# 68 picked columns for attention rows, one matmul for an image sum, full row tiles out of PSUM

### What does this kernel compute?

```python
tokens = concat([cls, patches @ W_map.T + b_map]) + positions          # 197 x 192
x = (tokens - mean(tokens)) / sqrt(var(tokens) + eps) * ln_w + ln_b    # over the whole image
h = tokens + attention(x, Wq, Wk, Wv)                                  # per head, softmax
n = layernorm(h)
h = h + attention(n @ w_attn + b_attn) @ w_proj + b_proj
n = layernorm(h)
f = relu(n @ W1.T + b1) @ W2.T + b2
h = h + layernorm(f @ Wo.T) * gamma + beta
```

### What does the change do?

Four things are changed.

- The attention rows: each of the 24 transposes of a unit (128 moving columns) is a matmul with a constant `pick` of 68 columns, which passes the 64 value columns of four heads and one sum column for each head. The stationary operand is the same.
- The image sum: one matmul over both row tiles with 4 moving columns stands in place of two that accumulate, with 2 each. VectorE adds the two tiles' parts with a reduction, and the subtraction and the added eps, which followed at once, are operations of their own behind a wait.
- In the embedding, the values, the projection and the last layer, the second row tile has 128 stationary columns instead of 69. The 59 extra ones are rows of the next image, or zeros.
- So one operation, 128 x 384, takes an image's rows out of PSUM where two of 128 x 192 and 69 x 192 did (values, `down`, `tok_next`, `h2`).

```diff
+PICK = 4 * DH + 4
...
-        xin = sb("xin", [P, IMGS, CH, S])
+        xin_flat = sb("xin", [P, IMGS * CH * S + PAD])
...
-                    k, count = B.job("var")
-                    pool.wait_ge(read[k], count)
+                    pool.wait_ge(varimg_done, i + 3)
...
-                nc.scalar.copy(down[0:ROWS[0], 2 * b, :], work[k][0:ROWS[0], 0:D])
-                nc.scalar.copy(down[0:ROWS[1], 2 * b + 1, :],
-                               work[k][0:ROWS[1], D:2 * D]).then_inc(read[k], 1)
+                nc.scalar.copy(down[:, 2 * b:2 * b + 2, :].rearrange("p t d -> p (t d)"),
+                               work[k][:, 0:2 * D]).then_inc(read[k], 1)
...
-                    for T in range(2):
-                        R = ROWS[T]
-                        last = nc.scalar.copy(
-                            val[s][0:R, 2 * b + T, :, 0:DH],
-                            work[k][0:R, T * D:(T + 1) * D].rearrange("p (h d) -> p h d", h=HEADS))
-                    last.then_inc(read[k], 1)
+                    nc.scalar.copy(
+                        val[s][:, 2 * b:2 * b + 2, :, 0:DH].rearrange("p t h d -> p (t h) d"),
+                        work[k][:, 0:2 * D].rearrange("p (h d) -> p h d", d=DH)).then_inc(read[k], 1)
...
-                    nc.vector.reciprocal(rden[0:R, T::2, heads], sums(T)[:, :, :, DH]).then_inc(rden_done[s], 1)
+                    nc.vector.reciprocal(rden[0:R, T::2, heads], sums(T)[:, :, 4 * DH:PICK]).then_inc(rden_done[s], 1)
...
-                    nc.vector.tensor_copy(mean_img[:], work[k][:, 0:IMGS])
-                    nc.vector.tensor_tensor(dev_img[:], mv_img[:, :, :, 0],
-                                            work[k][:, 0:IMGS].unsqueeze(1).broadcast_to((P, 2, IMGS)),
-                                            ALU.subtract).then_inc(read[k], 1)
+                    nc.vector.tensor_reduce(mean_img[:], work[k][:, 0:2 * IMGS].rearrange("p (t b) -> p b t", t=2),
+                                            AX.X, ALU.add).then_inc(read[k], 1)
+                    dve.wait_ge(read[k], count)
+                    for T, R in enumerate(ROWS):
+                        nc.vector.tensor_tensor(dev_img[0:R, T, :], mv_img[0:R, T, :, 0], mean_img[0:R, :],
+                                                ALU.subtract).then_inc(dev_done, 1)
...
-                    nc.vector.tensor_scalar(var_img[:], work[k][:, 0:IMGS], LN_EPS, None,
-                                            ALU.add).then_inc(read[k], 1)
+                    nc.vector.tensor_reduce(var_sum[:], work[k][:, 0:2 * IMGS].rearrange("p (t b) -> p b t", t=2),
+                                            AX.X, ALU.add).then_inc(read[k], 1)
+                    dve.wait_ge(read[k], count)
+                    nc.vector.tensor_scalar(var_img[:], var_sum[:], LN_EPS, None, ALU.add).then_inc(varimg_done, 1)
...
-                for T in range(2):
-                    R = ROWS[T]
-                    last = nc.vector.tensor_tensor(dst[0:R, 2 * b + T, :], work[k][0:R, T * D:(T + 1) * D],
-                                                   other(2 * b + T, T, R), ALU.add)
-                last.then_inc(read[k], 1)
+                nc.vector.tensor_tensor(dst[:, 2 * b:2 * b + 2, :],
+                                        work[k][:, 0:2 * D].rearrange("p (t d) -> p t d", t=2),
+                                        other, ALU.add).then_inc(read[k], 1)
...
-                    last = nc.tensor.transpose(ps[0:R, n * P:(n + 1) * P], attT[:, four, b, COLS[T]], ident)
+                    last = nc.tensor.matmul(ps[0:R, n * PICK:(n + 1) * PICK], attT[:, four, b, COLS[T]], pick,
+                                            start=True, stop=True)
...
+            def whole_tile(at, T):
+
+                return slice(at + T * P, at + (T + 1) * P)
...
-                            last = nc.tensor.matmul(ps[0:ROWS[T], T * D:(T + 1) * D],
-                                                    xT_[half][:, b, COLS[T]], w[half],
+                            last = nc.tensor.matmul(ps[:, T * D:(T + 1) * D],
+                                                    xT_[half][:, whole_tile(b * S, T)], w[half],
...
-                            last = nc.tensor.matmul(ps[0:ROWS[T], T * D + c0:T * D + c1],
-                                                    xT[0][half][:, b, COLS[T]],
+                            last = nc.tensor.matmul(ps[:, T * D + c0:T * D + c1],
+                                                    xT[0][half][:, whole_tile(b * S, T)],
...
-                for T in range(2):
-                    last = nc.tensor.matmul(ps[:, 0:IMGS], avg[0:ROWS[T], :], rhs(T),
-                                            start=T == 0, stop=T == 1)
-                last.then_inc(full[k], 1)
+                nc.tensor.matmul(ps[:, 0:2 * IMGS], avg, rhs, start=True, stop=True).then_inc(full[k], 1)
...
-                            last = nc.tensor.matmul(ps[0:ROWS[T], T * D:(T + 1) * D],
-                                                    xin[:, b, ch, COLS[T]], wm[:, ch, :],
+                            last = nc.tensor.matmul(ps[:, T * D:(T + 1) * D],
+                                                    xin_flat[:, whole_tile((b * CH + ch) * S, T)], wm[:, ch, :],
```

More of the change, by code:

```diff
@@ L47 @@
 COLS = [slice(0, P), slice(P, S)]
+PAD = 2 * P - S
 NT = 2 * IMGS
@@ L63 @@
           ("wv2", 2 * D), ("wp", 2 * D), ("w1", 2 * INNER), ("w2", 2 * INNER), ("wo", 2 * D),
-          ("b2", 2 * P), ("bv1", D), ("gam", D), ("bet", D), ("ident", P), ("avg", P)]
+          ("b2", 2 * P), ("bv1", D), ("gam", D), ("bet", D), ("ident", P), ("avg", P), ("pick", PICK)]
 CONST = {}
@@ L194, in vit_tower @@
         value_w, proj_w, up_w = [c("wv1", 2), c("wv2", 2)], c("wp", 2), c("w1", 2)
-        ident, avg = c("ident"), c("avg")
+        ident, avg, pick = c("ident"), c("avg"), c("pick")
         pos_bias = sb("pos_bias", [P, 2, D])
@@ L198, in vit_tower @@
         down_b = sb("down_b", [P, D])
-        xin = sb("xin", [P, IMGS, CH, S])
+        xin_flat = sb("xin", [P, IMGS * CH * S + PAD])
+        xin = xin_flat[:, 0:IMGS * CH * S].rearrange("p (b c s) -> p b c s", b=IMGS, c=CH)
         tok_next = sb("tok_next", [P, NT, D])
@@ L209, in vit_tower @@
         mean_img = sb("mean_img", [P, IMGS])
+        var_sum = sb("var_sum", [P, IMGS])
         var_img = sb("var_img", [P, IMGS])
@@ L214, in vit_tower @@
         xw = xl = sb("xw_xl", [P, NT, D])
-        xT = [[sb(f"xT{s}{k}", [P, IMGS, S]) for k in "AB"] for s in (1, 2)]
-        aT = [sb(f"aT{k}", [P, IMGS, S]) for k in "AB"]
-        fT = [sb(f"fT{k}", [P, IMGS, S]) for k in "AB"]
+        xT = [[sb(f"xT{s}{k}", [P, W + PAD]) for k in "AB"] for s in (1, 2)]
+        aT = [sb(f"aT{k}", [P, W + PAD]) for k in "AB"]
+        fT = [sb(f"fT{k}", [P, W]) for k in "AB"]
         parts = [sb(f"parts{s}", [P, 3, PARTS, W], BF16) for s in (1, 2)]
@@ L247, in vit_tower @@
         h2b = sb("h2b", [P, NT, D])
-        hid = sb("hid", [P, IMGS, S])
+        hid = sb("hid", [P, W + PAD])
         down = sb("down", [P, NT, D])
@@ L284, in vit_tower @@
         bst1_done, mvimg_done = sem("bst1_done"), sem("mvimg_done")
-        sq_done, e_done = sem("sq_done"), sem("e_done")
+        dev_done, sq_done, e_done = sem("dev_done"), sem("sq_done"), sem("e_done")
+        varimg_done = sem("varimg_done")
         rstdimg_done = sem("rstdimg_done")
@@ L312, in load_x @@
             def load_x(u):
-                sp.dma_start(xin[:].rearrange("p b c s -> p (b c s)"),
+                sp.dma_start(xin_flat[:, 0:IMGS * CH * S],
                              x[u].rearrange("p b c s -> p (b c s)") if isinstance(u, int)
@@ L560, in evacuate @@
                     act.wait_ge(full[k], n)
-                    nc.scalar.copy(dst[half][0:rows, :, :].rearrange("p b s -> p (b s)"),
-                                   work[k][0:rows, 0:W]).then_inc(read[k], 1)
+                    nc.scalar.copy(dst[half][0:rows, 0:W], work[k][0:rows, 0:W]).then_inc(read[k], 1)
             def body(B):
@@ L613, in body @@
                     act.wait_ge(full[k], n)
-                    nc.scalar.activation(hid[:].rearrange("p b s -> p (b s)"), work[k][:, 0:W],
+                    nc.scalar.activation(hid[:, 0:W], work[k][:, 0:W],
                                          ACT.Relu).then_inc(read[k], 1)
@@ L625, in _ @@
                 nc.vector.memset(val[s][:, :, :, DH:2 * DH], 1.0)
+            for t in (xT[0][0], xT[1][0], aT[0], hid):
+                nc.vector.memset(t[:, W:], 0.0)
+            nc.vector.memset(xin_flat[:, IMGS * CH * S:], 0.0)
             for t in (xT[0][1], xT[1][1], aT[1], fT[1]):
-                nc.vector.memset(t[DB:P, :, :], 0.0)
-            for t in (mv_img, *mv, tok_next, att, h2, down, yn, maxes):
+                nc.vector.memset(t[:], 0.0)
+            for t in (mv_img, dev_img, *mv, tok_next, att, h2, down, yn, maxes):
                 nc.vector.memset(t[:], 0.0)
@@ L636, in _ @@
             for t in (xT[0][1], xT[1][1], aT[1], fT[1]):
```

(44 more changed lines are left out.)

### Where does the old version spend its time?

One profiled execution on the slowest core, in us unless ns is written; L12 is line 12 of the kernel. 1 busy time (PEld: TensorE's weight loads), 2 busy tenths in 40 slices (PEclk: granted clock), 3 DMA queues, 4 the chain that ended last, 5 costly groups with the idle time before them and its releaser, 6 DMA issues.

```text
span 4160.2 us, 118697 instructions
## 1 busy us (share of the span) xinstructions
PE 3979.1 (96%) x37256; PEld 2933.9 (71%) x37256; DVE 2844.3 (68%) x8798; ACT 2490.4 (60%) x6081; POOL 2117.6 (51%) x2759
## 2 busy tenths in 40 slices
PE   6999999999999999999999999999999999999986
PEld 4677777777777777777777777777777777777763
DVE  3676676677676776776776776776766766766762
ACT  1466666666666566566566666666666666666654
POOL 3454554554554555555555555555555555555532
PEclk8999999999999999999999999999999999999997
DMA  3445445545545545545544544554554554454431
GB/s 100 85 78 90 84 74 90 86 72 90 88 71 89 83 79 87 81 82 85 82 83 82 83 85 79 83 87 79 81 89 80 79 88 83 77 89 84 75 53 27
DMA packets 384896, 337.45 MB, mean 81 GB/s; under 512 B 51792, under 2 KB 376528, under 8 KB 376528
## 3 DMA queue, kind: packets, MB, share of 16 engines
q1 hardware_dynamic: 384848, 336.83, 49.3%
HBM read 81.23 MB, written 19.37 MB: 24 GB/s over the span
## 4 chain that ended last, share of the span: by engine, by line
PE 70%; DVE 9%; ACT 9%; issue 7%; POOL 3%; SPq 1%; DVEq 0%; DMA 0%; ACTq 0%; POOLq 0%
PE work L1030 12%; PE av_bank L944 11%; PE work L929 9%; PE mx_bank L893 9%; PE work L988 8%; PE work L999 7%; PE work L955 5%; ACT probs L511 3%; PE work L975 3%; DVE maxes L653 3%; PE work L1132 2%; PE work L1010 2%; ACT xn L553 2%; POOL rstd L400 2%; DVE bst L709 1%
## 5 line engine op out<-in xcount | busy, mean ns | idle before, releaser
L653 DVE TENSOR_REDUCE maxes<-mx_bank 128x2 f32<-128x394 f32 (+1 forms) x3072 | 1635.6, 559 | 653.2 <-PE mx_bank L893 640.2
L511 ACT ACTIVATE probs<-work 128x394 f32<-128x394 f32 (+1 forms) x3072 | 1333.8, 499 | 436.7 <-PE work L929 427.2
L893 PE MATMUL mx_bank<-stack_k,stack_q 96*128 96x197 bf16 (+1 forms) x6144 | 1020.8, 253 | 48.3 <-DVE maxes L653 19.7
L929 PE MATMUL work<-stack_q,stack_k 99*128 99x197 bf16 (+1 forms) x6144 | 959.8, 252 | 24.9 <-ACT probs L511 19.4
L383 POOL TENSOR_TENSOR parts<-rest,ones 128x394 bf16<-128x394 f32 x384 | 323.5, 842 | 967.8 <-DVE rest L696 967.8
L893 PEld LDWEIGHTS mx_bank<-stack_k,stack_q 96*128 96x128 bf16 (+1 forms) x6144 | 545.0, 107 | 303.6 <-DVE maxes L653 162.1
L929 PEld LDWEIGHTS work<-stack_q,stack_k 99*128 99x128 bf16 (+1 forms) x6144 | 524.6, 105 | 273.7 <-ACT probs L511 183.6
L944 PE MATMUL av_bank<-probs,val 128*32 128x197 f32 x12288 | 660.9, 336 | 9.6 <-ACT probs L511 1.3
L1030 PE MATMUL work<-const,xin 128*128 128x192 f32 (+1 forms) x3072 | 543.8, 327 | 0.7 <-DVE down_b L643 0.7
L1030 PEld LDWEIGHTS work<-const,xin 128*128 128x128 f32 (+1 forms) x3072 | 455.7, 166 | 27.8 <-DVE down_b L643 1.2
L944 PEld LDWEIGHTS av_bank<-probs,val 128*32 128x32 f32 x12288 | 321.8, 109 | 201.9 <-ACT probs L511 70.4
(11 more groups left out here) (120 smaller groups left out, 5879.0 us busy)
## 6 DMA issues: line engine op xcount, KB each, us to landing
xin<-x_dram SPq DMA_DIRECT2D x64, 1182.0 KB, 5.2
stack_q<-parts SPq DMA_DIRECT2D x768, 98.5 KB, 3.6
stack_k<-parts SPq DMA_DIRECT2D x768, 98.5 KB, 5.0
stack_q<-parts SPq DMA_DIRECT2D x768, 49.2 KB, 4.4
stack_k<-parts SPq DMA_DIRECT2D x768, 49.2 KB, 2.4
out_dram<-res SPq DMA_DIRECT2D x64, 192.0 KB
out_dram<-res SPq DMA_DIRECT2D x64, 103.5 KB
const<-const_dram SPq DMA_DIRECT2D x1, 3683.0 KB, 11.7
```

What stands on the lines that cost most here:

```text
L511: nc.scalar.activation(probs[0:ROWS[T], q % 2, T, 2 * hp:2 * hp + 2, :], sc_bank[step % len(RING)][0:ROWS[T], 0:2 * S].rearrange("p (h s) ...
L653: nc.vector.tensor_reduce(maxes[0:ROWS[T], 2 * b + T, h:h + 2], mx_bank[step % 2][0:ROWS[T], 0:2 * S].rearrange("p (h s) -> p h s", h=2), ...
L893: last = nc.tensor.matmul(mx_bank[step % 2][0:ROWS[T], h * S:(h + 1) * S], part(stack_q[s], KS, h0 + h, b, COLS[T]), part(stack_k[s], KS, ...
L929: last = nc.tensor.matmul(sc_bank[step % len(RING)][0:ROWS[T], h * S:(h + 1) * S], part(stack_k[s], KM, h0 + h, b, COLS[T]), part(stack_q[ ...
```

### What were the times without the change?

| engine | busy us (share of the span) | instructions |
|---|---|---|
| TensorE, matmul | 3979.1 (96%) | 37256 |
| TensorE, weight load | 2933.9 (71%) | 37256 |
| VectorE | 2844.3 (68%) | 8798 |
| ScalarE | 2490.4 (60%) | 6081 |
| GpSimd | 2117.6 (51%) | 2759 |

### Did it help?

The edit cost 2.4% of the run time.

The changed kernel took 4267.28 us (median of 4 runs) against 4167.16 us before: a ratio of 1.0238 with a 95% interval of 1.0218 to 1.0258, so about 99 us slower, 1.55 us for each of the 64 bodies. One of its four runs took 4535.84 us, was disturbed and is left out of the ratio.

What follows compares the result with a forecast made beforehand. TensorE was taken to set the time. Terms of -0.1 + 0.12 - 0.36 + 0.25 - 0.3 = -0.4 us a body, about 25 us in 64 bodies, gave 4143 us, range 4105 to 4178 us.

Steps and rivals of the forecast that it cites:

- TensorE sets the time: Whole kernel: TensorE is busy for 96% of the span and holds 70% of the chain that ended last.
- The price of a pick matmul: Attention rows: eight instructions with 68 moving columns take 2 x 0.17 + 2 x 0.11 = 0.56 us.
- What it was compared with: Attention rows: four transposes take 0.59 us in the chain; 0.1 us a body is taken off over six groups.
- The wider second tiles: 192 moving columns: longer load stays hidden; values of attention 1: two matmuls of 64 columns cost 0.12 us more.
- single evacuations: Adds, value copies and copies of `down`: 0.3 us saved in the chain, the rest hidden on ScalarE and VectorE.
- The image sums: Two sums a body: TensorE saves 0.36 us, with 0.25 us given back for VectorE's added operation and wait.
- The way to the other side: Pick matmul 0.03 us dearer, VectorE delaying maxima: +0.7 and +0.2 us a body, about 4190 us; slower by over 0.2%: 0.15.

### Why was the prediction wrong?

**The main cause, measured.** The change is 2.4% slower (ratio 1.0238) because the attention rows' 24 transposes a body became 24 ordinary float32 matmuls. The pick matmuls alone, put into the kernel before, took 4265.09 us against 4163.4; the changed kernel with only the transposes put back took 4167.09. A float32 transpose is one instruction in the trace (1536 for 64 x 24), an ordinary float32 matmul is two (3072), and each of the two loads the stationary operand again, as the loads show before and after:

```profile
L955 PEld LDWEIGHTS work<-const,attT 128*128 128x128 f32 (+1 forms) x1536 | 164.5, 149 | 51.2 <-issue 40.1
```

```profile
L959 PEld LDWEIGHTS work<-const,attT 128*128 128x128 f32 (+1 forms) x3072 | 296.4, 166 | 50.4 <-issue 40.1
```

With 128 stationary columns such an instruction takes 0.11 us however few columns move: with 34 moving columns instead of 68 the changed kernel got at most 8 us faster (4259.51 us, where 4263 is the changed kernel on the same scale), while with 69 stationary columns instead of 128 the pick matmuls alone fell from 4265.09 to 4189.84 us. The change made the operand small that was hidden, and doubled the loads that were not.

The Trainium skill, "TensorE: Matmul & The Clock Gate", section "LDWEIGHTS (loading the stationary operand)", gives a load time of the stationary columns divided by 1.2, in ns, and no dependence on the rows. An estimate by it is 107 ns for 128 columns and 57.5 ns for 69. The trace agrees within 5 ns: 0.11 us an instruction with 128 stationary columns, and 0.50 us for eight of 69, 0.0625 each. The same page of the Trainium skill lists, in its table of terms under xbus, a transpose mode that it calls 4x faster for float32. Here the transpose was about twice as fast as an ordinary float32 matmul with the same 128 moving columns, 0.44 against 0.91 us for four.

**"TensorE sets the time", right.** It was 96% busy before and after, and 105.6 us more of its busy time made 103.5 us more of span. Its speed had no part in it: the mean granted clock was 0.987 in both traces.

**The price of a pick matmul, the step that failed.** The prediction put four of them at 0.56 us, from a pair of instructions with 128 stationary and 64 moving columns that it took to cost 0.17 us. That was the distance from the start of that pair to the start of the next in the timeline. The gap belongs to no single pair: when the values had 128 stationary columns throughout, it was still 0.17 us, but the pattern of four instructions repeated every 0.44 to 0.45 us, which is 0.22 a pair. The trace of the kernel before showed it too. In the same stretch the weight loads of the pairs with 128 stationary columns start 0.22 us apart, with 128 moving columns and with 64:

```profile
2009.73 0.30 PEld L1010 LDWEIGHTS work<-const,xT1A 128*128 128x128 f32 x2
2009.95 0.30 PEld L1010 LDWEIGHTS work<-const,xT1B 128*128 128x128 f32 x2
2010.17 0.20 PEld L1010 LDWEIGHTS work<-const,xT1A 128*69 128x69 f32 x2
```

With 0.22 us four pick matmuls are 2 x 0.22 + 2 x 0.11 = 0.66 us, and the trace of the changed kernel has 0.67.

**What it was compared with, the larger half of the same failure.** The 0.56 us, a steady price, was set against 0.59 us for four transposes. A body's chain has six pieces of attention rows, each of them four transposes before and four pick matmuls, eight instructions, now. But 0.59 us is a piece that stands behind the product of probabilities and values, or behind the small matmuls of the maxima (L962 before the change). There a piece is 0.15 to 0.17 us longer whatever it holds: 0.59 against 0.44 for four transposes, 0.84 against 0.67 for four pick matmuls, 1.08 against 0.91 for four ordinary ones with 128 moving columns. In the middle of the scores the four transposes took 0.44 us. Steady price against steady price it is 0.67 against 0.44; piece against piece 0.84 against 0.59. Both give 0.23 to 0.25 us more, six times a body: 1.46 us, 93 us in 64 bodies, where the prediction had -0.1 us a body. For each piece 0.11 us of the error is the price and 0.15 to 0.17 the comparison. The pick matmuls measured alone cost 102 us. The other 8 us are partly in the work that follows, which got 0.05 us longer in the embedding and in the values.

**The wider second tiles, term too small and in the wrong place.** Forecast: 0.12 us a body more, and 0.3 us less by the single evacuations. In the trace of the changed kernel the values took 1.78 us instead of 1.53, of which 0.20 is the wider load (1.73 us with only the transposes put back) and the rest comes with the pick matmuls; the transposes behind the values took 1.48 us instead of 1.54. In the embedding the longer load stayed hidden in the first 36 instructions (5.85 us before, and with the transposes back), but its last part, between the maxima, has 0.07 us more. The evacuations gave about 0.11 us in the chain and not 0.3: 0.06 us at the adds and 0.05 around the copies of `down`. The value copies gave 0.05 us (0.41 to 0.36), which ScalarE's next copy took back (0.45 to 0.50): from their start to TensorE's next matmul the chain has 1.01 us in both traces. Measured alone, with transposes and image sums as before, the wider tiles and single evacuations took 4170.66 us: they cost 7 us, 0.11 a body, where the forecast had -0.18.

**The image sums, right in sign and about right in size.** TensorE saves 0.22 us at each sum, 0.36 to 0.14. At the first sum VectorE takes it back. The stretch in the chain of the kernel before (start us, us, what):

```profile
2057.06 0.36 PE work L1018 x4
...
2058.32 0.15 DVE mean_img L732
...
2058.93 0.61 DVE rest L696
...
2061.01 0.36 PE mx_bank L893 x2
```

and of the changed kernel:

```profile
2046.60 0.16 DVE mean_img L734
2046.79 0.06 DVE dev_img L738
...
2047.07 0.11 DVE dev_img L738
...
2047.58 0.61 DVE rest L698
...
2049.66 0.36 PE mx_bank L897 x2
```

From the mean to the next big operation VectorE had 0.61 us before and has 0.98 now, a reduction, a wait and two subtractions. From the image sum to the maxima's next matmul it was 3.95 us and is 4.10 (from 2045.56). Only the second sum's gain is kept: 0.07 us a body, with the 0.15 us lost at the first. Measured, the new sums are worth about 4 us in the 64 bodies (4167.09 us with them, 4170.66 without, both with the transposes as before), where the forecast had 7.

**The way to the other side.** The prediction named it as the pick matmul costing 0.03 us more than the pair of 64 columns showed, with VectorE's delay of the maxima on top, put about 4190 us on it, and gave slower a chance of 0.15. Its own terms, -0.4 + 0.7 + 0.2 = +0.5 us a body, are 32 us and about 4200. The 0.03 us was right in mechanism and size: 0.67 against 0.56 us for four. What it lacked was the other half, the comparison. The pick matmul costs about 0.06 us more than the transpose (1.46 us a body for 24), and this way had 0.025 (-0.1 + 0.7 = 0.6 us).

### What carries over to other kernels?

Before a transpose is traded for a matmul that picks fewer columns, price each instruction by the larger of its stationary load and its moving columns, as these float32 runs had it, and count the instructions: a float32 matmul has two, each with a load of its own. Take that price from a whole period of a steady stretch, not from the gap between two starts, and compare it with the old operation in the same surroundings. To cut columns from the moving operand pays only where they, and not the stationary ones, are the longer side.

### What did the runs show of the hardware?

- An ordinary float32 matmul with 128 moving columns is two instructions of 0.11 us (eight in 0.91 us); the same transpose with the transpose form is one of 0.11 us (four in 0.44). For 24 in a body and 64 bodies that is 187 us of 4163.
- In ordinary float32 matmuls the cut from 128 to 68 moving columns was worth 85 us (4350.45 to 4265.09), all of it by the account above in the tiles with 69 stationary columns, and a further cut from 68 to 34 was worth 3 to 8.
- With 192 moving columns the load of 128 stationary ones was hidden: 36 instructions took 5.85 us, 0.16 each, with half of them at 69 stationary columns and with all at 128.
- A VectorE operation on 2 elements a partition took 899 ns on average. It read the sum from SBUF and added eps (L754); before, the like operation read PSUM and took 146. In the timeline of the changed kernel:

```profile
2051.60 1.96 POOL L455 TENSOR_TENSOR xw_xl<-xd_xg,const 128x384 f32<-128x384 f32 x2
...
2052.66 0.93 DVE L754 TENSOR_SCALAR var_img<-var_sum 128x2 f32<-128x2 f32 x1
```

It ended at 2053.59, 0.03 us after GpSimd's operations on SBUF (2053.56), and in ten more bodies, from 443 to 3920 us, the distance is 0.02 to 0.03 us. That it waited for them is suggested by this and was not tried. It costs nothing that the times show: the kernel with it took 4167.09 us, that with the old image sums 4170.66.
